# An audio tower with its residual kept token-major, the norms moved into neighbouring stages, and the patch embedding in plain fp32

## What was changed

The residual becomes one token-major tile `h` (128 rows, 24 tiles, 192 channels). Embed multiplies in plain fp32, in one pass, with a row tile of the samples stationary and 192 columns of the weight moving; ScalarE first copies each half group of `x` from sample order to patch-major order. The norm of a row tile is taken by `bn_stats` and `bn_aggr` on VectorE, a square root on ScalarE and a reciprocal, tile by tile, in three places: inside embed, inside both routes, and inside the gather of experts 0; TensorE turns the normed tile. The stages of the norms are gone. The output of attention 1 goes to a tile `mixed` and is turned and added in the second route. Attention 0 projects to rows, and takes its channel maxima from per-group maxima made in embed. Semaphores are cleared within the next GpSimd stage.

```diff
...
+    def norm_stats(self, dve, j, src, stat, mv, stat_made, mv_made):
+
+        r = ROWS[j % Q3]
+        dve.bn_stats(stat[0:r, j % 4, :], src).then_inc(stat_made, 1)
+
+        def second():
+            dve.wait_ge(stat_made, j + 1)
+            dve.bn_aggr(mv[0:r, j, :], stat[0:r, j % 4, :]).then_inc(mv_made, 1)
+
+        return second
...
+            xs = [[sb(f"x_half{i}{a}", [96, HT * PATCH]) for a in range(2)] for i in range(SLOTS)]
+            xp = [sb(f"x_patch{i}", [96, PATCH, GT]) for i in range(2)]
...
-                        parts = ((wT_high, low[s]), (wT_low, high[s]), (wT_high, high[s]))
-                        for n, (w, x) in enumerate(parts):
-                            for k in range(2):
-                                cols, rows = seg(k)
-                                for p in range(PATCH):
-                                    mm = pe.matmul(psY[s][k][0:rows, 0:GT], w[:, p, cols], x[:, :, p:N * PATCH:PATCH],
-                                                   start=(n == 0 and p == 0), stop=(n == 2 and p == PATCH - 1))
...
+                def tile(j):
+                    g, q = j // Q3, j % Q3
+                    s, r = g % SLOTS, ROWS[q]
+                    if q < 2:
+                        pe.wait_ge(sorted_p[s][q], g // SLOTS + 1)
+                    if j >= YB:
+                        pe.wait_ge(y_kept, j - YB + 1)
+                    for p in range(PATCH):
+                        mm = pe.matmul(psY[j % YB][0:r, 0:C], xp[g % 2][0:CH, p, 128 * q:128 * q + r], wT[0:CH, p, :],
+                                       start=(p == 0), stop=(p == PATCH - 1))
+                    mm.then_inc(y_done, 1)
+
+                def turn(j):
+                    r = ROWS[j % Q3]
+                    pe.wait_ge(normed, j + 1)
+                    if j >= 2:
+                        pe.wait_ge(x_kept, j - 1)
+                    for k in range(2):
+                        mm = pe.transpose(psT[j % 2][0:CA, 128 * k:128 * k + r], xn[j % 2][0:r, CA * k:CA * k + CA], self.ident[0:r, 0:r])
+                    mm.then_inc(x_turned, 1)
+
+                for j in range(RT + LAG):
+                    if j < RT:
+                        tile(j)
+                    if j >= LAG:
+                        turn(j - LAG)
...
+                for j in range(RT + 1):
+                    if j < RT:
+                        r = ROWS[j % Q3]
+                        dve.wait_ge(y_done, j + 1)
+                        dve.tensor_tensor(h[0:r, j, :], psY[j % YB][0:r, 0:C], bias[0:r, :], ALU.add).then_inc(y_kept, 1)
+                    if j >= 1:
+                        invert(j - 1)
+                    if j < RT:
+                        dve.wait_ge(y_kept, j + 1)
+                        aggregate = self.norm_stats(dve, j, h[0:r, j, :], stat, mv, stat_made, mv_made)
+                    if j >= 1:
+                        normalise(j - 1)
+                    if j < RT:
+                        aggregate()
+                    if j >= 6 and j % Q3 == 0:
+                        largest(j // Q3 - 2)
...
+                def sort_patches(g, a):
+
+                    s = g % SLOTS
+                    act.wait_ge(x_in[s][a], 16 * (g // SLOTS + 1))
+                    if g >= 2:
+                        act.wait_ge(y_done, Q3 * (g - 1))
+                    act.activation(xp[g % 2][0:CH, :, HT * a:HT * a + HT], xs[s][a][0:CH, :].rearrange("c (t p) -> c p t", p=PATCH),
+                                   ACT.Copy).then_inc(sorted_p[s][a], 1)
...
+                for j in range(RT + 2):
+                    if j % Q3 < 2 and j // Q3 + 1 < G:
+                        sort_patches(j // Q3 + 1, j % Q3)
+                    if j < RT:
+                        r = ROWS[j % Q3]
+                        act.wait_ge(mv_made, j + 1)
+                        act.activation(dev[0:r, j:j + 1], mv[0:r, j, 1:2], ACT.Sqrt, bias=self.eps[0:r, 0:1]).then_inc(rooted, 1)
+                    if j >= 2:
+                        keep(j - 2)
...
-                            mm = pe.matmul(ring[s][0:CA, 0, 0:GT], wT[k][0:r, 3, CA * m:CA * m + CA], oT[0:r, k, :],
-                                           start=(k == 0), stop=(k == 1))
+                        for q in ((0, 1), (2,))[m]:
+                            for k in range(2):
+                                r = CA + k
+                                mm = pe.matmul(ring[s][0:ROWS[q], q % 2, 0:C], oT[0:r, k, 128 * q:128 * q + ROWS[q]], wT[k][0:r, 3, :],
+                                               start=(k == 0), stop=(k == 1))
...
-                    dve.tensor_reduce(gmax[:, k:k + 1], xT[k][0:CA, :], AX.X, ALU.max, apply_absolute_value=True)\
-                       .then_inc(maxed, 1)
+                dve.tensor_reduce(gmax[:, :], self.gmax[:, :, :], AX.X, ALU.max).then_inc(maxed, 2)
...
+                self.clear_semaphores(pool)
...
+                def turn_mixed(j):
+
+                    r, at = ROWS[j % Q3], GT * (j // Q3) + 128 * (j % Q3)
+                    if j >= 2:
+                        pe.wait_ge(h_made, j - 1)
+                    for k in range(2):
+                        mm = pe.transpose(psM[j % 2][0:r, CA * k:CA * k + CA], self.mixed[:, k, at:at + r], self.ident[0:CA, 0:CA])
+                    mm.then_inc(mixed_turned, 1)
...
+                for j in range(RT + LAG):
+                    if last and j < RT:
+                        turn_mixed(j)
+                    if 2 <= j < RT + 2:
+                        turn(j - 2)
+                    if j >= LAG:
+                        scores(j - LAG)
...
-                def stage(i, s):
-
-                    for a in range(S):
-                        for k in range(2):
-                            dve.tensor_copy(staged[s][a][0:CA, k, :], sources[a][k][0:CA, bass.ds((i * 2 + s) * GT, GT)])\
-                               .then_inc(staged_in[s], 1)
...
+                for j in range(RT + 1):
+                    r = ROWS[j % Q3]
+                    if last and j < RT:
+                        dve.wait_ge(mixed_turned, j + 1)
+                        dve.tensor_tensor(h[0:r, j, :], h[0:r, j, :], psM[j % 2][0:r, 0:C], ALU.add).then_inc(h_made, 1)
+                    if j >= 1:
+                        invert(j - 1)
+                    if j < RT:
+                        if last:
+                            dve.wait_ge(h_made, j + 1)
+                        aggregate = self.norm_stats(dve, j, h[0:r, j, :], stat, mv, stat_made, mv_made)
+                    if j >= 1:
+                        normalise(j - 1)
+                    if j < RT:
+                        aggregate()
+                    if j >= 6 and j % Q3 == 0:
+                        keep_scores(j // Q3 - 2)
+                keep_scores(G - 1)
...
+    def gather_norm(self, name, pos, sorted_y, load_next):
...
+                for j in range(RT + 1):
+                    r = ROWS[j % Q3]
+                    if j < RT:
                         if j % Q3 == 0:
                             dve.wait_ge(ready[j // Q3], 16 * Q3)
-                        dve.scalar_tensor_tensor(out=got[0][0:r, j, :], in0=got[0][0:r, j, :], scalar=weight[0][0:r, j:j + 1],
-                                                 in1=h_rows[0:r, j, :], op0=ALU.mult, op1=ALU.add).then_inc(mixed, 1)
-                    for j in range(RT):
+                        dve.tensor_tensor(h[0:r, j, :], h[0:r, j, :], got[0:r, j, :], ALU.add).then_inc(h_made, 1)
+                    if j >= 1:
+                        invert(j - 1)
+                    if j < RT:
+                        dve.wait_ge(h_made, j + 1)
+                        aggregate = self.norm_stats(dve, j, h[0:r, j, :], stat, mv, stat_made, mv_made)
+                    if j >= 1:
+                        normalise(j - 1)
+                    if j < RT:
+                        aggregate()
...
-        t.layernorm("norm1")
         t.attention0()
-        t.layernorm("norm2")
-        t.experts("ffn0", ["L0_ffn_gate_w", "L0_ffn_gate_b", "L0_ffn_gate_center", "L0_ffn_w1", "L0_ffn_b1", "L0_ffn_w2",
-                           "L0_ffn_b2"], TILES0, last=False)
-        t.clear_semaphores()
+        t.close_semaphores()
         with ExitStack() as scope:
             loaded = t.attention1_loads(scope)
-            t.layernorm("norm3", load_next=loaded[0])
+            t.experts("ffn0", ["L0_ffn_gate_w", "L0_ffn_gate_b", "L0_ffn_gate_center", "L0_ffn_w1", "L0_ffn_b1", "L0_ffn_w2",
+                               "L0_ffn_b2"], TILES0, last=False, load_next=loaded[0])
+            t.close_semaphores()
             t.attention1(loaded)
-        t.layernorm("norm4")
...
```

More of the change, by code:

```diff
@@ L38 @@
 EPS = 1e-5
-CONSTANTS = 17
+CONSTANTS = 16
 O1, O3 = 8, 4
@@ L59, in __init__, with clear_semaphores, close_semaphores @@
         self.used = []
+        self.dirty = set()
     def semaphore(self, scope, name):
         handle = scope.enter_context(self.nc.semaphore(name))
+        assert handle.num not in self.dirty, name
```

(142 more changed lines are left out.)

396 lines of the change are left out of this document (125 added, 271 removed).

## What the kernel has to compute

```python
h = L0_tok(x, W, b)                  # einsum('bnf,ef->bne', patches, W) + b, f = 90*16 = 1440
h = h + L0_attn(layernorm(h), ...)   # 12 heads of 16; inputs scaled per channel by a power of two
                                     # taken from max |x| over all tokens and from max |weight|
h = h + L0_ffn(layernorm(h), ...)    # 4 experts 192 -> 768 -> 192, exact gelu, the best expert of each token
h = h + L1_attn(layernorm(h), ...)   # 12 heads; 1x1 convolutions mix the 144 maps of scores, no softmax
h = h + L1_ffn(layernorm(h), ...)    # 8 experts 192 -> 768 -> 192, relu, the best two of each token, weighted
# layernorm(x) = (x - mean) / sqrt(var + 1e-5), over the 192 channels
```

## The kernel as it stood

| quantity | value |
|---|---|
| median of 3 runs (range) | 2172.93 us (2159.18 to 2175.07) |
| span of the profiled execution | 2157.5 us (its own time isn't recorded apart; the fastest run is 2159.18 us) |
| busy share: PE, PEld, DVE, ACT, POOL | 87%, 59%, 46%, 29%, 8% |
| mean granted TensorE clock | 0.870 |
| embed: PE, 3 x 256 instructions, 96x368 moving | 81.4, 81.3, 81.3 us busy; last bias copies at 268.81 us |
| embed: ACT copy 96x2944 to the high part, x16 | 2.647 us each |
| norms: PE mean x128, var x512, spread x64 | 54.9, 54.2, 40.8 us busy |
| norms: ACT square root of 92x4, x32; a table load | 0.257 us; 1.283 us |
| x loads, 16 of 1035.0 KB | 7.9 us from issue to landing (median) |

### One profiled run, no edit

How to read it: one execution, slowest core, us unless ns; L and a number is a source line. 1 busy time by engine, 2 the same in 40 slices (tenths; PEclk the granted TensorE clock), 3 DMA queues, 4 the chain that set the end, 5 groups by cost and what they waited for, 6 DMA issues and landing times. The chain is left out here.

```text
span 2157.5 us, 28681 instructions
## 1 busy us (share of the span) xinstructions
PE 1867.8 (87%) x9483; PEld 1281.6 (59%) x9484; DVE 990.2 (46%) x2020; ACT 619.7 (29%) x920; POOL 179.1 (8%) x239
## 2 busy tenths in 40 slices
PE   5999978999998469957899999999997809999991
PEld 4888745666655447735555555555555806777771
DVE  4222064555544212224486778677766332222223
ACT  2222032232222012202165556555652201111110
POOL 1000000000000210040000000000000043000045
PEclk9999976878866579966899999999997558999996
DMA  5322000000001411110000000000000772111123
GB/s 139 79 61 57 0 11 1 0 0 0 0 0 38 125 40 31 33 50 9 0 1 1 0 0 0 0 0 0 0 0 0 182 233 69 32 33 33 33 71 88
DMA packets 70370, 78.15 MB, mean 36 GB/s; under 512 B 6836, under 2 KB 59767, under 8 KB 70330
## 3 DMA queue, kind: packets, MB, share of 16 engines
q1 hardware_dynamic: 63420, 64.10, 11.2%
q0 software_dynamic: 6912, 13.58, 2.1%
HBM read 47.87 MB, written 29.79 MB: 36 GB/s over the span
## 5 line engine op out<-in xcount | busy, mean ns | idle before, releaser
L927 PE MATMUL a_ps_ring<-a_kmix,a_q_masked 102*92 102x368 f32 x768 | 253.7, 475 | 14.5 <-ACT a_kmix L1014 8.1
L1676 PE MATMUL ffn_ps_hid<-ffn_w,ffn_xt 96*128 (+1 forms) x632 | 224.6, 498 | 0.6 <-issue 0.6
L1087 DVE SCALAR_TENSOR_TENSOR a_mid<-a_maps,a_conv_wide,a_mid 92x368 f32<-92x368 f32 x336 | 200.9, 598 | 11.9
L1726 ACT ACTIVATE ffn_hid<-ffn_ps_hid 128x768 f32<-128x768 f32 x79 | 64.1, 811 | 453.9 <-PE ffn_ps_hid L1676 453.9
L927 PEld LDWEIGHTS a_ps_ring<-a_kmix,a_q_masked 102*92 102x92 f32 x768 | 116.8, 159 | 118.4 <-issue 33.0
L1044 ACT ACTIVATE a_maps<-a_ps_ring 92x736 f32<-92x736 f32 x192 | 149.7, 780 | 118.0 <-PE a_ps_ring L927 118.0
L1693 PE MATMUL ffn_ps_y<-ffn_w,ffn_hidT 128*128 x948 | 167.2, 326 | 2.5 <-DVE ffn_hidT L1738 2.5
L902 PE MATMUL a_ps_ring<-xT,a_kmixT 96*96 (+3 forms) x512 | 164.9, 473 | 0.0
L1676 PEld LDWEIGHTS ffn_ps_hid<-ffn_w,ffn_xt 96*128 96x128 f32 (+1 forms) x632 | 116.8, 195 | 68.4 <-issue 7.2
L1693 PEld LDWEIGHTS ffn_ps_y<-ffn_w,ffn_hidT 128*128 128x128 f32 x948 | 152.2, 190 | 3.5 <-issue 3.0
L1734 DVE COPY ffn_xt<-ffn_ps_x_turned 96x256 f32<-96x256 f32 x79 | 33.2, 420 | 212.9 <-PE ffn_ps_x_turned L1664 212.9
(11 more groups left out here) (237 smaller groups left out, 2715.8 us busy)
## 6 DMA issues: line engine op xcount, KB each, us to landing
x_half<-in_x SPq DMA_DIRECT2D x16, 1035.0 KB, 7.9
ffn_x_tile<-ffn_sorted_x SPq DMA_DIRECT2D x79, 96.0 KB, 1.9
ffn_sorted_y<-ffn_y SPq DMA_DIRECT2D x79, 96.0 KB, 1.6
ffn_sorted_x<-zeros SPq DMA_DIRECT2D x1, 5088.0 KB, 18.6
ffn_sorted_y<-zeros SPq DMA_DIRECT2D x1, 5088.0 KB, 21.0
ffn_w<-in_L_ffn_W SPq DMA_DIRECT2D x2, 2304.0 KB
ffn_w<-in_L_ffn_W SPq DMA_DIRECT2D x8, 576.0 KB
ffn_sorted_x<-zeros SPq DMA_DIRECT2D x1, 2496.0 KB, 10.3
```

Of the source, the lines that this page charges most:

```text
L927: mm = pe.matmul(ring[job % 2][0:NN, j, 0:O1 * N], qm[:, p // 3, p % 3, b, :], kmix[:, p // 3, b, :, :], start=True, stop=True)
L1087: ins = dve.scalar_tensor_tensor(out=mid[p % 2][:, :, :], in0=m[:, :, o, :], scalar=const(p, W2 + o), in1=mid[p % 2][:, :, :], op0=ALU.mul ...
L1676: mm = pe.matmul(psH[s][:, half, 0:F // 2], xt[s][0:r, k, :], w1[k][0:r, :, :].rearrange("c e f -> c (e f)")[:, bass.ds(e * F + half * (F ...
L1726: act.activation(hid[s][:, :].rearrange("p (a f) -> p a f", a=2), psH[s][:, :, 0:F // 2], func).then_inc(h_kept[s], 1)
```

## On the chip

Run time went down by 6.6%.

The changed kernel takes 2028.62 us (median of 4 runs, 2026.64 to 2031.68) against 2172.98 us for the kernel before (4 runs). The ratio is 0.9337, with a 95% interval of 0.9308 to 0.9367: 6.6% faster. The forecast was 1948 us with a range of 1915 to 1985 us, so the direction was right and the size was not: less than two thirds of the expected gain came. The profiled execution of the changed kernel has a span of 2029.9 us.

The account below looks back on a forecast made before the run. It took TensorE to bound the embed and three-engine chains the norms. Savings of 145 + 25 + 25 + 26 + 8 = 229 us, some 220 likely, gave a 1938 us span; plus 10, 1948 us, range 1915 to 1985 us.

Parts of the forecast that it names:

- The first attention: First attention: projection with 192 columns and the dropped full-width maximum were to save 8 us.
- The step that failed: Embed on TensorE: 32 instructions of 0.17 us make a tile 5.3 us, 5.6 us with transposes, 24 tiles 134 us.
- 229 us of gain: Whole kernel: summed savings of embed, three later norms and first attention, of which some 220 us were taken as likely.
- ScalarE's sorting copies: Embed: two copies per group, 2.65 us each as contiguous copies, were to stay below the 17 us of a group.
- the rival to the forecast: Slower kernel: ScalarE's strided copies (170 us) and table reloads in three stages (184 us), ending near 2190 us; chance 0.01.
- The row-wise chain: Second and fourth norm: estimated 1.4 us a tile, 1.8 us with residual add, so 34 and 43 us.
- 25 us were forecast at each route: Second and fourth norm with routing: the row-wise chain replacing norm plus staging was to save 25 us each.
- In the gather: Gather, semaphore clearing and third norm: one VectorE-bound pass of about 55 us, 26 us less.

## Looking back

### Why the prediction was wrong

**The main cause of the gain is that the four norm stages are gone, and not the new embed.** In the kernel before, each norm had a stage of its own of some 39 us. GpSimd shows their heads and what comes behind (start us, us, instruction); the ends of the first and third are the heads of the attentions at 308.17 and 1020.68 us, the starts of the second and fourth 653.78 and 1648.02 us:

```profile
269.68 1.42 POOL L365 MEMSET norm_diag<- 32x368 f32 x4 [261.89 <-POOLq L129]
692.72 0.14 POOL L1357 IOTA ffn_e_int<- 128x4 int32 x1 [37.51 <-POOLq L285]
981.77 1.43 POOL L365 MEMSET norm_diag<- 32x368 f32 x4 [12.77 <-POOLq L68]
1686.85 0.13 POOL L1357 IOTA ffn_e_int<- 128x8 int32 x1 [37.40 <-POOLq L285]
```

Together the four are 155 us. The stages that took the norms in hardly grew: the two routes from 42.0 to 44.3 and from 57.5 to 61.5 us, the embed from 269.7 to 278.3 us; the gather with the clearing of semaphores fell from 42.6 to 37.7 us. That leaves 145 us, 29.9 at the embed and 115.2 at the three later places. The first attention took 17.2 us back. All this is read from the two profiled executions; no run put a norm stage back alone. The embed's own products gave nothing: the old ones ended at 268.8 us, the new ones at 273.7 us.

**The step that failed: a tile of the embed costs 32 x 0.17 = 5.3 us.** (By the rounded price the product is 5.4 us; the slip is too small to matter.) The forecast took 0.17 us for 192 columns from the expert loop, whose shape is nearly the same, and came to 134 us for 24 tiles. Measured are 10.45 us a tile and 257 us. The expert loop runs at the upper level of TensorE's clock (2.4 GHz), the embed at the lower (1.2 GHz), and the forecast did not ask at which level its new stage would run. Shown by runs: with a burst of 16 other products ahead of the embed and nothing else changed, a tile takes 5.4 us, the first attention starts at 161.0 us, and the kernel takes 1909.9 us, 0.8845 of the kernel before. So the price of the shape was right and the clock under it was not; that costs the stage 278.3 - 161.0 = 117 us.

**How the errors add up.** The forecast counted 229 us of gain and the spans show 127.6: the embed 115 us less, the first attention 25 us less, the three later norms 39 us more. The forecast median was missed by 81 us only, since it had also kept 9 us of the 229 back. With the clock raised, the kernel takes 1909.9 us and lies below the stated range of 1915 to 1985 us: the low clock hid that the norms had been underestimated.

**Why the clock stays low.** The embed's products contract over 90 rows. A burst of 48 instructions with 90 rows kept the lower pace for all of its 29.7 us; the same with 96 rows took 17.07 us, rising in it; products of 96 rows in the embed's own shape and sums raised it too. The embed itself was not tried with 96 rows. Doubling the moving columns of the 90-row products did not raise it in 499 us. A clock raised by a burst right ahead of them was kept by the 90-row products for all 24 tiles. There is one exception: with three quarters of the embed's products left out, so that a transpose of 112 or 128 rows stood after every 8 instructions, the clock rose once, near 42 us, and was low again behind an idle time of 3.73 us. So the rows are what mattered between two bursts that were alike otherwise, and why the number of rows matters stays open. The old embed, 96 rows of which six hold zeros, rounded operands and a stride of 16 samples, did not raise it either in 240 us; which of its traits is to blame was not tried.

**The change of form could not pay at equal clock.** The old embed moved, per group, 3 x 2 x 16 x 368 = 35,300 columns at one cycle each (368 columns in 0.312 us at 1.2 GHz). The new one moves 3 x 16 x 2 x 192 = 18,400 at two cycles each, 36,900 cycles. Per group 30 us became 32 us, transposes included. The forecast set an upper-level price for the new embed against the old one's measured time, which is that of the lower level. The record of the granted clock did not warn of it, as it says 1.00 for the old embed; with a burst ahead of the old embed, the same pace stood at a recorded 0.50.

The durations had held the hint in the trace before. The Trainium skill, page "TensorE: Matmul & The Clock Gate", section "Single matmul latency", gives for a single bf16 product of N columns (219 + N) / 1.2 ns at the lower and (398 + N) / 2.4 ns at the upper clock. As an estimate from these formulas, 368 columns take 489 or 319 ns; the old embed's instructions last 489 ns, and the trace agrees with the lower. With two cycles for each of 192 columns (384 in place of N), the estimate is 502 or 326 ns; the expert loop shows 326 ns, the new embed 528 ns, which is nearer the lower.

**ScalarE's sorting copies** were forecast at 2.65 us, the time of contiguous ones. With the stride they take 5.17 us each, 83 us in all, and stayed hidden under TensorE. With three quarters of the products left out they became the bound, and the first attention started at 119.5 us. In the embed no table load came between copy and square root after the first, at 29.19 us: the rival to the forecast, which counted 184 us of such loads and copies at a quarter of the speed, did not occur; the copies ran at half the speed. Its 2190 us does not follow from its terms either: copies and loads in the embed (231 in place of 134 us) and the loads of the other two stages (123 us), added to the forecast of 1948 us, give some 2170 us.

**The norms.** The row-wise chain was well sized: 1.15 us a tile in the route of experts 0, against 1.4 us estimated. What was sized too small is what it saves: 25 us were forecast at each route, and 36.6 and 34.8 us came, since the old norm stage of 39 us went and the route behind it grew by 2 to 4 us only. This is VectorE in the route of experts 0, one tile of the changed kernel (start us, us, instruction):

```profile
655.27 0.16 DVE L1387 RECIPROCAL ffn_inv<-ffn_dev 128x1 f32<-128x1 f32 x1 [0.24 <-ACT ffn_dev L1352]
655.35 0.34 DVE L125 BATCH_NORM_STATS2 ffn_stat<-h 128x6 f32<-128x192 f32 x1
655.61 0.36 DVE L1392 TENSOR_SCALAR ffn_x_rows<-h,ffn_mv,ffn_inv 128x192 f32<-128x192 f32 x1
655.89 0.18 DVE L129 BATCH_NORM_AGGREGATE ffn_mv<-ffn_stat 128x2 f32<-128x6 f32 x1
656.43 0.16 DVE L1387 RECIPROCAL ffn_inv<-ffn_dev 128x1 f32<-128x1 f32 x1 [0.36 <-ACT ffn_dev L1352]
```

In the gather the forecast took 55 us, bound by VectorE. It is bound by GpSimd's 24 indirect transfers, which start at 891.73 to 921.28 us, one each 1.3 us; VectorE needs 1.2 us a tile and keeps up, so the stage ends 37.7 us after it starts.

**The first attention** was to give 8 us and took 17.2 us more. No cost or gain of the change can be read from that, for the stage moves by as much between executions of like code. Of the old kernel it took 345.6 us in one execution (granted clock 0.78) and 357.9 us in another, in which only a burst ahead of the embed was added (0.74). Of the new kernel it took 362.8 us (0.75, of which the first 20 us or so stand under a 1.00 that is too high), 357.5 us with the embed's columns doubled (0.77, with the same fault), 356.9 us with a burst of 16 ahead of the embed (0.73), 363.6 us with three quarters of the embed's products left out (0.72), 362.6 us with three bursts (0.71) and 373.5 us with two (0.69). At 0.73 to 0.74 the old and the new form take nearly the same, 357.9 and 356.9 us. By and large the time follows the clock; why the clock of this stage differs between executions was not tried.

### What to carry to other kernels

Before a rate is carried from one stage to another, compare the time of one instruction per column in both: it tells the clock that each runs at, where the record of the clock may not. A long stage of products that contract over fewer rows than the rest should be looked at for the lower clock; a short burst of 96-row products right ahead of it was worth 127 us of span here, 117 of them in the stage itself. And a norm of a token-major tile, a reciprocal, two statistics and one scaling, hides well in another stage that already goes tile by tile: a stage of 39 us became 2 to 4 us more of a route.

### What the runs showed of the hardware

- TensorE, busy without a gap for 257 us with 90-row fp32 products and a few transposes, stayed at the lower level of its clock; it rose inside bursts of 96-row products of 12.65 to 19.11 us. With a quarter of the 90-row products between the transposes the clock rose once, for some 3 us. The Trainium skill, page "TensorE: Matmul & The Clock Gate", section "What's actually happening", has the upper clock follow from TensorE having been busy; these runs do not bear that out for the 90-row products.
- The record of the granted clock reads 1.00 from the start of the execution until the first change that it holds, even where the instructions run at 1.2 GHz: the burst of 90 rows at 0.62 us and that of 96 rows at 0.31 us both stand under 1.00. From the first recorded fall on, record and pace agreed in the stretches looked at (10.16 us for 32 at 0.50). The Trainium skill, page "TensorE: Matmul & The Clock Gate", section "Seeing it yourself", warns that these events have been seen to be unreliable, and these runs agree.
- An idle time of 3.91 us on TensorE was followed by a recorded fall of the clock, and the old embed behind it did not raise it again in 240 us.
- ScalarE's copy of 2944 elements a row takes 2.65 us contiguous and 5.17 us when it reads with a stride of 64 bytes.
